# An earlier gather and scratch, a cyclic scratch and one 128-partition transfer of right sides in a recommendation tower

### Which function is being tuned?

```python
e = jnp.stack([tbl_f[ids[:, f]] for f in range(39)], axis=1)   # (1024, 39, 16)
x0 = xk = e
for idx, (W, b) in enumerate([(w0, b0), (w1, b1), (w2, b2)]):  # w0 (39, 39, 128), w1 and w2 (39, 64, 128)
    z = relu(jnp.einsum('bhd,bkd,hks->bsd', x0, xk, W) + b[None, :, None])
    if idx != 2:
        xk = z[:, :64, :]
        direct.append(z[:, 64:, :])
    else:
        direct.append(z)
z = jnp.sum(jnp.concatenate(direct, axis=1), axis=-1)          # (1024, 256)
h = jnp.concatenate([z, dense_ctx], axis=1)                    # 272 wide
h = relu(h @ W_top1 + b_top1)
h = relu(h @ W_top2 + b_top2)
y = h @ W_top3                                                 # (1024, 1)
```

### What does the change do?

Rows and scratch are made one tile earlier: GpSimd gathers tile k+4 (before: k+3) in tile k, and the ring of gathered rows keeps its 4 slots. SyncE's order in tile k is now the sides of tile k+2, then store and repetition of tile k+3, then the spreads of tile k+1. The scratch holds the 40 rows followed by three repetitions of the 39 (157 rows in place of 60), made by one transfer of 240 KB in place of one of 40 KB. Block n holds the distances 3c+n in place of 7n+c, in 40 partitions in place of 39, so that partition p of the right sides at step c is scratch row p+3c for all 128 partitions: one transfer of 128 x 7 pieces of 2 KB (1.84 MB) in place of three of 39 x 14 KB. The left sides are three transfers of 40 rows. The copy of the left factor on ScalarE moves from the sixth slot of layer 1 to the end of layer 1's roundings. The multiplications and the contraction of layer 0 take 120 partitions in place of 117.

```diff
--- before.py
+++ after.py
@@ -15,11 +15,11 @@
 DISTANCES = FIELDS // 2 + 1
 BLOCKS = 3
 SPREAD = -(-DISTANCES // BLOCKS)
-PAIR_ROWS = BLOCKS * FIELDS
-L0_TAIL = (BLOCKS - 1) * FIELDS
-SCRATCH_ROWS = FIELDS + BLOCKS * SPREAD
 OWN_ROWS = FIELDS + 1
-WRAP = SCRATCH_ROWS - OWN_ROWS
+PAIR_ROWS = BLOCKS * OWN_ROWS
+L0_TAIL = (BLOCKS - 1) * OWN_ROWS
+REPEATS = 3
+SCRATCH_ROWS = OWN_ROWS + REPEATS * FIELDS
 CHUNKS = 20
 PAIRS = CHUNKS // 2
 QUAD = 4
@@ -137,7 +137,7 @@
 
         s_gathered = [sem(f"rows_gathered{n}") for n in range(GATHERED_RING)]
         s_written = sem("rows_written_to_scratch")
-        s_wrapped = sem("rows_wrapped")
+        s_repeated = sem("rows_repeated")
         s_sides = [sem(f"sides_loaded{n}") for n in range(2)]
         s_x0 = [sem(f"x0_rows_spread{q}") for q in range(QUADS)]
         s_left = sem("left_in_psum")
@@ -194,29 +194,32 @@
             def rows_of(k, first, end):
                 return x0t[k, first * SAMPLES:end * SAMPLES, :].rearrange("r d -> (r d)")
 
-            def wrap(k):
+            def store(k):
 
                 n = k % GATHERED_RING
                 sp.wait_ge(s_gathered[n], 16 * GATHERS * (k // GATHERED_RING + 1))
                 sp.dma_start(rows_of(k, 0, OWN_ROWS).rearrange("(p x) -> p x", p=GATHER),
                              gathered[:, n, :, :].rearrange("p g d -> p (g d)")).then_inc(s_written, 16)
+
+            def repeat(k):
+
                 sp.wait_ge(s_written, 16 * (k + 1))
-                sp.dma_start(rows_of(k, OWN_ROWS, SCRATCH_ROWS).rearrange("(a b) -> a b", a=16),
-                             rows_of(k, 1, 1 + WRAP).rearrange("(a b) -> a b", a=16)).then_inc(s_wrapped, 16)
+                piece = FIELDS * COLS // 16
+                after, once = rows_of(k, OWN_ROWS, SCRATCH_ROWS), rows_of(k, 1, OWN_ROWS)
+                sp.dma_start(bass.AP(after.tensor, after.offset, [[piece, 16], [FIELDS * COLS, REPEATS], [1, piece]]),
+                             bass.AP(once.tensor, once.offset, [[piece, 16], [0, REPEATS], [1, piece]])).then_inc(s_repeated, 16)
 
             def sides(k):
 
-                sp.wait_ge(s_wrapped, 16 * (k + 1))
+                sp.wait_ge(s_repeated, 16 * (k + 1))
                 if k >= 2:
                     sp.wait_ge(s_mm[0], k - 1)
                 for n in range(BLOCKS):
-                    part = slice(FIELDS * n, FIELDS * (n + 1))
-                    sp.dma_start(left_sb[part, k % 2, :], rows_of(k, 0, FIELDS).rearrange("(h c) -> h c", c=COLS)).then_inc(s_sides[k % 2], 16)
-                for n in range(BLOCKS):
-                    part = slice(FIELDS * n, FIELDS * (n + 1))
-                    start = rows_of(k, SPREAD * n, SCRATCH_ROWS)
-                    windows = bass.AP(start.tensor, start.offset, [[COLS, FIELDS], [1, SPREAD * COLS]])
-                    sp.dma_start(right_sb[part, k % 2, :, :].rearrange("p c s -> p (c s)"), windows).then_inc(s_sides[k % 2], 16)
+                    part = slice(OWN_ROWS * n, OWN_ROWS * (n + 1))
+                    sp.dma_start(left_sb[part, k % 2, :], rows_of(k, 0, OWN_ROWS).rearrange("(h c) -> h c", c=COLS)).then_inc(s_sides[k % 2], 16)
+                start = rows_of(k, 0, SCRATCH_ROWS)
+                windows = bass.AP(start.tensor, start.offset, [[COLS, 128], [BLOCKS * COLS, SPREAD], [1, COLS]])
+                sp.dma_start(right_sb[:, k % 2, :, :], windows).then_inc(s_sides[k % 2], 16)
 
             def spread(k, q):
 
@@ -237,12 +240,14 @@
             sp.dma_start(split_stage[2], w2_split).then_inc(s_wsplit, 16)
             sp.dma_start(w_whole[1][:, :, :].rearrange("p c s -> p (c s)"), w1_whole).then_inc(s_wwhole, 16)
             sp.dma_start(w_whole[2][:, :, :].rearrange("p c s -> p (c s)"), w2_whole).then_inc(s_wwhole, 16)
-            wrap(0)
+            store(0)
+            repeat(0)
             sides(0)
             sp.wait_ge(s_w0_ready, 1)
             for q in range(QUADS):
                 spread(0, q)
-            wrap(1)
+            store(1)
+            repeat(1)
             sides(1)
             sp.dma_start(top1_sb[0:HALF, 0, :], w_top1[HALF:SIZE, :]).then_inc(s_top, 16)
             sp.dma_start(top1_sb[HALF:SIZE, 0, :], w_top1[0:HALF, :]).then_inc(s_top, 16)
@@ -250,10 +255,14 @@
             sp.dma_start(top1_dense_sb[:, :], w_top1[2 * SIZE:, :]).then_inc(s_top, 16)
             sp.dma_start(top2_sb[:, :, :], w_top2.rearrange("(m p) n -> p m n", p=128)).then_inc(s_top, 16)
             sp.dma_start(dense_sb[:, :], dense).then_inc(s_top, 16)
+            store(2)
+            repeat(2)
             for k in range(TILES):
                 if k + 2 < TILES:
-                    wrap(k + 2)
                     sides(k + 2)
+                if k + 3 < TILES:
+                    store(k + 3)
+                    repeat(k + 3)
                 if k + 1 < TILES:
                     for q in range(QUADS):
                         spread(k + 1, q)
@@ -287,7 +296,7 @@
                                         ALU.subtract).then_inc(s_low_gpsimd[la], 1)
 
             pool.wait_ge(s_index, 1)
-            for k in range(3):
+            for k in range(4):
                 for g in range(GATHERS):
                     gather(k, g)
             for k in range(TILES):
@@ -295,10 +304,10 @@
                 for la in (1, 2):
                     for j in of_kind(la, "P"):
                         subtract(k, la, j)
-                        gather(k + 3, g)
+                        gather(k + 4, g)
                         g += 1
                 for g in range(g, GATHERS):
-                    gather(k + 3, g)
+                    gather(k + 4, g)
 
 
         @block.tensor
@@ -534,7 +543,7 @@
 
                 if k >= TILES:
                     return
-                act.wait_ge(s_sides[k % 2], 2 * BLOCKS * 16 * (k // 2 + 1))
+                act.wait_ge(s_sides[k % 2], (BLOCKS + 1) * 16 * (k // 2 + 1))
                 if k > 0:
                     act.wait_ge(s_prod[0], 2 * k)
                 nc.scalar.activation(spare_ps[0:PAIR_ROWS, 0, :], left_sb[0:PAIR_ROWS, k % 2, :], ACT.Copy).then_inc(s_left, 1)
@@ -615,8 +624,7 @@
                     round_high(k, 1, j)
                     if j == 4:
                         take_z2(k - 1)
-                    if j == 5:
-                        take_left(k + 2)
+                take_left(k + 2)
                 take_z1(k)
                 for j in range(PAIRS):
                     round_high(k, 2, j)
@@ -676,8 +684,9 @@
 
     def by_distance(w, distances):
 
-        full = np.where(distances[:, :, None], w, np.zeros_like(w))
-        return full.reshape(FIELDS, BLOCKS, SPREAD * SIZE).transpose(1, 0, 2).reshape(PAIR_ROWS, SPREAD * SIZE)
+        full = np.zeros((OWN_ROWS, *w.shape[1:]), w.dtype)
+        full[:FIELDS] = np.where(distances[:, :, None], w, full[:FIELDS])
+        return full.reshape(OWN_ROWS, SPREAD, BLOCKS, SIZE).transpose(2, 0, 1, 3).reshape(PAIR_ROWS, SPREAD * SIZE)
 
     other = (h + j) % FIELDS
     w1_split, w1_whole = chunks_of(a["L0_rec_w1"], 1)
```

### Where does the old version spend its time?

How to read it: one execution, slowest core, us unless ns; L and a number is a source line. 1 busy time by engine, 2 the same in 40 slices (tenths; PEclk the granted TensorE clock), 3 DMA queues, 4 the chain that set the end, 5 groups by cost and what they waited for, 6 DMA issues and landing times.

```text
span 2026.0 us, 12724 instructions
## 1 busy us (share of the span) xinstructions
PE 1362.5 (67%) x4188; PEld 834.0 (41%) x4188; DVE 1127.2 (56%) x964; ACT 675.8 (33%) x774; POOL 1000.7 (49%) x612
## 2 busy tenths in 40 slices
PE   1277665687667776666876757765668775678698
PEld 0144334444334443333443434433334443444365
DVE  1366545565445665455664466654566364666583
ACT  1134222343323343223432333432243332334342
POOL 6165445564445654455643456544556344655262
PEclk9698777888779887778887878877788887788798
DMA  7755446655446554456554465554565535665460
GB/s 177 150 123 127 101 100 132 146 114 123 103 99 144 126 125 105 102 126 146 120 126 98 95 146 127 124 106 102 124 145 122 123 82 111 146 135 116 107 141 1
DMA packets 53689, 241.49 MB, mean 119 GB/s; under 512 B 14123, under 2 KB 24107, under 8 KB 29270
## 3 DMA queue, kind: packets, MB, share of 16 engines
q1 hardware_dynamic: 43382, 238.03, 53.7%
q0 software_dynamic: 10240, 2.64, 1.4%
HBM read 237.99 MB, written 3.94 MB: 119 GB/s over the span
## 4 chain that ended last, share of the span: by engine, by line
DMA 38%; issue 24%; POOL 23%; PE 8%; SPq 3%; ACT 3%; DVE 1%; POOLq 0%; ACTq 0%
DMA right_sb<-x0t 17%; POOL low L286 16%; DMA gathered<-in_table,index_sb 11%; POOL gathered L275 7%; DMA x0t<-gathered 4%; DMA x0t<-x0t 3%; PE z_ps L337 2%; ACT high L551 2%; SPq L214 2%; DMA x_rows<-x0t 2%; SPq L219 1%; PE z_ps L359 1%; PE z_ps L345 1%; PE z_ps L316 1%; DVE kept L465 1%
## 5 line engine op out<-in xcount | busy, mean ns | idle before, releaser
L286 POOL TENSOR_TENSOR low<-kept,high 128x1024 fp32r<-128x1024 f32 x288 | 690.9, 2400 | 946.4 <-ACT high L551 918.8
L345 PE MATMUL z_ps<-high,w_high 128*128 128x512 f32 x960 | 438.9, 457 | 572.5 <-ACT high L551 572.3
L465 DVE TENSOR_TENSOR kept<-x_rows,z_ps 128x1024 f32<-128x1024 f32 x448 | 535.2, 1213 | 298.8 <-ACT z_ps L554 253.3
L345 PEld LDWEIGHTS z_ps<-high,w_high 128*128 128x128 f32 x960 | 196.5, 205 | 673.3 <-ACT high L551 577.2
L346 PE MATMUL z_ps<-high,w_low 128*128 128x512 f32 x960 | 408.2, 425 | 0.0
L359 PE MATMUL z_ps<-low,w_high 128*128 128x512 f32 x960 | 381.5, 478 | 36.9 <-POOL low L286 36.9
L551 ACT ACTIVATE high<-kept 128x1024 fp32r<-128x1024 f32 x288 | 304.6, 1058 | 266.5 <-DVE kept L465 153.9
L485 DVE TENSOR_TENSOR right_sb<-right_sb,spare_ps 117x2048 f32<-117x2048 f32 x64 | 126.5, 2017 | 469.7 <-ACT spare_ps L540 469.7
L337 PE MATMUL z_ps<-kept,w_whole 128*128 128x512 f32 (+1 forms) x640 | 340.2, 653 | 4.4 <-DVE kept L465 4.4
L275 POOL DMA_INDIRECT gathered<-in_table,index_sb x320 | 309.6, 968 | 62.0 <-issue 50.8
L475 DVE TENSOR_TENSOR low<-passing_ps,high 128x1024 fp32r<-128x1024 f32 x192 | 234.2, 1220 | 97.7 <-ACT high L551 48.9
(11 more groups left out here) (22 smaller groups left out, 153.7 us busy)
## 6 DMA issues: line engine op xcount, KB each, us to landing
x_rows<-x0t SPq DMA_DIRECT2D x320, 512.0 KB, 9.7
right_sb<-x0t SPq DMA_DIRECT2D x96, 546.0 KB
left_sb<-x0t SPq DMA_DIRECT2D x96, 78.0 KB
gathered<-in_table,index_sb POOLq DMA_INDIRECT x320
x0t<-gathered SPq DMA_DIRECT2D x32, 80.0 KB, 1.8
x0t<-x0t SPq DMA_DIRECT2D x32, 40.0 KB, 2.0
kept<-in_w_split SPq DMA_DIRECT2D x1, 1024.0 KB, 10.7
kept<-in_w_split SPq DMA_DIRECT2D x1, 896.0 KB, 8.4
```

The source lines that it names most:

```text
L286: nc.gpsimd.tensor_tensor(low_of(k, la, j), product_of(k, la, j), high_of(k, la, j).bitcast(f32), ALU.subtract).then_inc(s_low_gpsimd[la], 1)
L345: nc.tensor.matmul(z, w_high[la][0:p, 2 * i + n, :], moving, start=(j == 0 and n == 0), stop=False)
L465: nc.vector.tensor_tensor(product_of(k, la, j), x0_rows[:, 2 * j:2 * j + 2, :], xk, ALU.mult).then_inc(s_prod[la], 1)
```

### What were the times without the change?

| what | value |
|---|---|
| median time of 3 executions | 2033.93 us |
| the profiled execution: its time, its span | 2027.82 us, 2026.0 us |
| busy TensorE (matmul) | 1362.5 us, 67% |
| busy VectorE | 1127.2 us, 56% |
| busy GpSimd | 1000.7 us, 49% |
| busy ScalarE | 675.8 us, 33% |
| mean granted TensorE clock | 0.824 |
| bytes moved by DMA, mean rate | 241.49 MB, 119 GB/s |
| `x_rows<-x0t` (spread), issues and size | 320 of 512.0 KB |
| `right_sb<-x0t`, issues and size | 96 of 546.0 KB |
| `left_sb<-x0t`, issues and size | 96 of 78.0 KB |
| ended last: DMA / issue / GpSimd / TensorE | 38% / 24% / 23% / 8% |

### What did the forecast say?

The DMA queue was to bound each tile: first spread, spreads, sides, copy, products and sums gave 44.4 us, taken as 45.5. Saving 16 us on each of 32 tiles turned 2034 into about 1525 us, range 1440 to 1650 us.

### What happened to the run time?

New time over old: 0.7166, so faster.

The changed kernel takes 1455.04 us (median, 1453.12 to 1462.56) against 2033.3 us before: ratio 0.7166, 95% interval 0.7138 to 0.7195, 28.3% less. Between the copies of the left factor of tile 3 and of tile 31 a tile takes 42.7 us on average ((1329.12 - 134.60) / 28), before 61.8 us ((1891.93 - 161.81) / 28).

A forecast was written before the change was run, and what follows sets the result against it.

The forecast's parts named there:

- The stall of 19.5 us a tile goes: ScalarE's wait at the copy of the left factor: all of it, 624.8 us over 32 tiles, was to vanish.
- The spreads, 2.4 us and then 25 us: DMA queue: first spread 2.4 us after layer 2 starts, then ten spreads, 5.24 MB at 225 GB/s, about 25 us.
- The sides, 10 to 12 us: DMA queue behind the spreads: 2.07 MB of sides in 2 KB pieces, 10 to 12 us, 11 in the sum.
- the sum of 44.4 us: One tile from layer 2 to the next: 2.4 + 25 + 11 + 0.6 + 4 + 1.4 us.
- The 1.1 us added to the sum for store and repetition: DMA queue: store and threefold repetition share it with the spreads and sides, so 45.5 us was taken for 44.4.
- Behind the landing 0.6 + 4 + 1.4 us: After the sides land: copy 0.6 us, two pair products of 2.0 us each, sums about 1.4 us, then layer 2.
- What ends last: End of a tile: the DMA queue was to finish last, at 45.5 us, with compute alone needing about 42 us.
- the 42 us that the prediction gave for compute alone: One tile with the stall gone: the engines' work alone would need about 42 us.
- The clock rises: TensorE: idling less, its clock, 0.80 over the tile and 1.00 in the busy stretch, should rather rise.
- The start: Before the tile loop: four tiles of gathers in place of three, costing some 10 us at most, partly hidden.
- The way to the slower side: SyncE and DMA queue: late gathers hold up spreads, 2 KB pieces at half rate; over 61 us a tile, 2060 us; slower 0.02.

### Why was the prediction nearly right, and which term was off?

**The cause.** The kernel before lost its time on one serial loop per tile: layer 2 starts (914.9 us), GpSimd works through its subtractions and the gathers between them (to 936.5 us), the last gather lands (944.1 us), then come the store to the scratch and its repetition, the sides (the left and right factors of layer 0, landed at 962.3 us), the copy of the left factor, the rest of layer 1 and the next layer 2. The sides landed 47.4 us after layer 2's start and 14.1 us more stood behind them. The change cuts that loop in three places, and each cut alone is worth a large part, measured with the other two left as they were before: moving ScalarE's copy of the left factor to the end of layer 1 took 248.7 us off (2030.2 to 1781.5 us), gathering the rows and making their scratch in DRAM a tile earlier took 206.8 us (2026.9 to 1820.1), and the longer cyclic scratch, which lets the right factors load in one 128-partition transfer, took 155.8 us (2026.9 to 1871.1). They add up to 611 us where all together gave 578 us. Taken out of the full change one at a time, the copy's place costs 214.5 us and the layout 143.4 us. In one tile: 14.1 us behind the landing became 5.7, the landing came 6.5 us sooner by the order (47.4 to 40.9) and 5.8 us sooner again by the layout (41.1 to 35.3). That is 8.4 + 6.5 + 5.8 = 20.7 us, and the traces have 61.5 (47.4 + 14.1) and 41.0 us at these places, 20.5 us apart; the 0.2 us are left because 40.9 and 41.1 come from two kernels that should agree. A part of the 14.1 us was the clock: in these 14 us TensorE came out of a stall, and the granted clock was 0.75. With only the copy put back, ten matmuls behind it took 5.15 us where such matmuls take 3.34 us at clock 1.00, so about 1.8 us of the 8.4 are the clock's.

**Size.** 1525 us were predicted, from 45.5 us a tile; measured were 1455 us and 42.7 us a tile on average. The direction, the range and most of the way the tile is put together held; one term was too large, and the path that was to end last did so only narrowly.

**The stall of 19.5 us a tile goes.** The prediction took ScalarE's wait for the right factors to go whole. The wait fell, but it was not removed: ScalarE still waits 7.2 us a tile for the sides (about 6 in the loop). The prediction argued from the length of the wait; what counts is what stands behind it. Moving the copy alone left 17.5 us of waiting in a tile and still saved 248.7 us, because the last rounding and TensorE's tail of layer 1 no longer stood behind it.

**The spreads, 2.4 us and then 25 us.** Counted from the start of layer 2, the ten broadcast transfers were to begin after 2.4 us and take 25 us. The first went out 2.4 us after layer 2's start (732.6 to 735.0). They ran at 214 GB/s, not 225, and had drained at about 761.9 us, where a product that waited for the last of them starts: 26.9 us, so the prediction had 1.9 us too little.

**The sides, 10 to 12 us: this is the step that failed.** The left and right factors of layer 0, 2.07 MB queued behind the spreads, were priced at 10 to 12 us, 11 in the sum. That is 172 to 207 GB/s, near the 175 GB/s of the old right transfers. From the end of the spreads to the landing it took about 6.0 us (761.9 to 767.9), and once the spreads were through, the right sides ran at 349 GB/s. The term was too large by about 5.0 us; less the 1.9 us above, that is 3.1 of the 3.4 us between the sum of 44.4 us and the tile of 41.0 us. The 1.1 us added to the sum for store and repetition (45.5 us) did not show in this tile.

Two things differ between the old right transfers (three of 39 partitions, rows of 14 KB) and the new one (128 partitions, pieces of 2 KB). The old ones kept the queues busy to 0.81 to 0.83, the new one to 0.99. The Trainium skill, page DMA: Bandwidth & Descriptors, section Why a DMA increments its semaphore by 16 and not by 1, says that a transfer is split over the largest number of engines up to 16 that divides the slowest dimension of both its sides, which makes 13 for 39 partitions and 16 for 128. By that rule the share would be 13/16 = 0.81, and the trace agrees with it; the trace does not list the engines. A share of 0.99 in place of 0.81 would by itself make 175 into 214 GB/s. The rest, 214 to 349, is a higher rate per busy queue. That is shown as a fact; which part of the new shape brings it is not.

**Behind the landing 0.6 + 4 + 1.4 us.** The copy, two pair products and the sums were measured at 0.6, 3.9 and 1.2, in all 5.7 us. Held.

**What ends last.** The prediction let the DMA queue end last in a tile. That was half right. The path through the transfers did set the start of layer 2 in the tile looked at, but by 1.4 us only: the relus of layer 1 ended at 772.2 us and layer 2 started at 773.6. In the chain that ended last in the whole kernel, transfers have 15%, TensorE 25% and GpSimd 24%, where transfers had 38% before; the chain passes through the sides of only seven tiles of the loop. These shares are rough: part of its "issue" time is GpSimd waiting for a rounding that itself came after the sides (8.0 us at 728 us). With three quarters of the spreads' bytes left out the kernel took 1405.9 us, so taking the transfers off the path is worth 1.5 us a tile and hardly more, since they are then 3% of the chain, and GpSimd (45%) and TensorE (24%) set the end. A tile then takes 41.1 us in the mean, close to the 42 us that the prediction gave for compute alone without a derivation; no single engine is busy that long (TensorE 37.8 us in the tile of 41.0).

**The clock rises.** It did, 0.824 to 0.958 on average, 0.80 to 1.00 over a tile; before, it stood at 0.50, the level of 1.2 GHz, while TensorE idled through the stall. TensorE's matmul time fell by 64.5 us (1362.5 to 1298.0); how much of that lay on the path is shown only for the matmuls behind the copy, about 1.8 us a tile. The Trainium skill, page TensorE: Matmul & The Clock Gate, section Part 1: The HAM clock gate, names the same two levels, the lower one when idle; the trace agrees, with 0.50 in the stall.

**The start.** Four tiles of gathers before the loop in place of three were priced at up to 10 us. No such cost shows: the copy of tile 3 comes at 134.6 us in place of 161.8 us.

**The way to the slower side.** The worry was that gathers land only after the long transfers have drained and hold SyncE up with the next spreads behind it. Half of it happened: gathers took 8.7 us to land and SyncE waited for them, and the store took 6.3 us to land where it took 1.8. In the tile looked at it cost nothing, since the repetition (issued at 768.1 us, 3.0 us) was through about 5 us before the next spread could go out (775.95 us). The other half, pieces of 2 KB at half the rate, came out the other way round.

### What carries over to other kernels?

Cost an in-order engine's wait by the work that stands behind it in its program, not by its length: the cheapest edit here, one copy of 0.6 us moved by four slots of layer 1, only one of which holds a rounding, was the largest single part. Write a periodic kernel as a loop from one period's start back to itself and look for every serial piece in it; parts of a change that cut different pieces nearly add (611 us alone, 578 us together) until the next path ends beside it, which here came within 1.4 us. Before carrying a transfer's rate over to a new shape, look at the DMA share in its window: 0.81 with idle engines around it was the mark of a shape that kept the rate down, and the new shape alone, in the same place and with the engines idle, brought it to 364 to 428 GB/s.

### What did the runs show of the hardware that was not expected?

The same kind of load ran at very different rates by its shape, with TensorE idle or busy alike. From the windows, GB/s divided by the DMA share (worked out here): the old right sides, 39 partitions and rows of 14 KB, 175 / 0.81 = 216; the spreads, 64 partitions and rows of 8 KB, 214 / 0.98 = 218; the right sides, 128 partitions and pieces of 2 KB, 349 / 0.99 = 353. With only a quarter of the spreads' bytes moved, the spreads also load 2 KB a partition, from the same repeated source, and a window with little but spreads in it shows 89 / 0.31 = 287. The columns are those of the windows above (window, its length, busy us of the engines, clock, DMA share, GB/s):

```profile
711.00:723.00 12.00, 12.00 (x44) 7.87 (x43) 11.60 (x11) 9.87 (x11) 10.84 (x7) 1.00 0.31 89
```

With the new layout alone in the kernel before the change, the slices of 0.23 us from 876 to 885 us show it with no engine at work. First line the share in tenths, second line GB/s:

```profile
DMA  0354651970899999999999999999998300000000
GB/s 0 36 55 173 246 219 55 118 46 27 291 401 410 382 364 391 391 382 410 382 382 382 419 410 364 428 391 382 410 382 328 109 27 27 27 0 0 0 0 0
```

The first slices are the left sides in transfers of 40 partitions, with a share of 0.3 to 0.6, the long stretch is the one transfer of 128 partitions at 364 to 428 GB/s. A window inside the left sides, 40 partitions with rows of 2 KB, gives 184 / 0.49 = 376:

```profile
876.60:877.40 0.80, 0.00 (x0) 0.00 (x0) 0.00 (x0) 0.00 (x0) 0.00 (x0) 0.50 0.49 184
```

Two accounts are open. That short pieces bring the high rate per busy queue fits all five readings (2 KB: 287, 353, 376; 8 and 14 KB: 218 and 216). That the number of partitions sets it fits the first three (39 and 64 partitions against 128), but neither the spreads of 2 KB on 64 partitions (287) nor the left sides on 40 (376). Both of these were taken with the queues half idle or more (shares 0.31 and 0.49), the other three with fuller ones, and length, source, number of partitions and load were not changed one at a time. So the cause stays open.
